# Paged attention: V gathered in whole rows into two sequence buffers

**Profiler page.** The page is one execution under the profiler, slowest core; times in us unless marked ns, Lnnn a source line. Parts: engine busy times, 40 slices in busy tenths (PEclk is TensorE's granted clock), DMA queues, the critical chain, the costliest instruction groups (busy, mean ns, idle before and its releaser), DMA issues.

```text
span 1237.0 us, 27562 instructions
## 1 busy us (share of the span) xinstructions
PE 1165.5 (94%) x7914; PEld 1001.0 (81%) x7914; DVE 844.2 (68%) x1861; ACT 811.9 (66%) x1823; POOL 717.9 (58%) x707
## 2 busy tenths in 40 slices
PE   2899998799998999999999999999998799999998
PEld 1467686578877999999999999999997777777763
DVE  5667886588823787777777777777876645555452
ACT  2366776688845888888888888888886622222210
POOL 0366779988820566676676666667666735534200
PEclk9899999999999999999999999999998999999999
DMA  8999757645565899989898989989994677776001
GB/s 339 414 409 366 279 157 233 209 154 156 191 175 145 271 310 331 326 292 331 295 325 301 325 292 317 316 286 309 320 312 139 231 249 252 265 240 185 4 1 68
DMA packets 216288, 312.93 MB, mean 253 GB/s; under 512 B 20420, under 2 KB 176836, under 8 KB 207108
## 3 DMA queue, kind: packets, MB, share of 16 engines
q1 hardware_dynamic: 189090, 224.34, 54.4%
q0 software_dynamic: 26240, 86.79, 20.4%
q10 hardware_dynamic: 866, 0.79, 0.2%
HBM read 265.57 MB, written 46.27 MB: 252 GB/s over the span
## 4 chain that ended last, share of the span: by engine, by line
PE 77%; POOL 7%; issue 4%; DVE 4%; DMA 3%; SPq 3%; ACT 2%; POOLq 0%; ACTq 0%; DVEq 0%
PE o_ps L1067 18%; PE s_ps L1030 16%; PE proj_ps L967 12%; PE acc L1121 12%; PE pt_ps L1045 9%; DMA w_sb<-w 2%; PE o_ps L1080 2%; PE acc L1157 2%; POOL straight L624 2%; PE l_ps L955 2%; POOL vt L614 2%; PE turn_ps L979 2%; DVE wo_lo L1410 2%; POOL rstd L629 2%; POOL meansq L626 1%
## 5 line engine op out<-in xcount | busy, mean ns | idle before, releaser
L614 POOL DMA_INDIRECT vt<-vcache,v_now x256 | 293.4, 1146 | 70.9 <-issue 64.1
L1067 PE MATMUL o_ps<-probs_t,vt 128*128 128x128 f32 x2048 | 271.5, 276 | 0.4 <-issue 0.3
L1373 DVE CUSTOM_DVE_ANT_0 probs<-s_ps,mask 128x544 f32<-128x544 f32 x256 | 184.0, 719 | 110.4 <-issue 108.9
L1067 PEld LDWEIGHTS o_ps<-probs_t,vt 128*128 128x128 f32 x2048 | 249.8, 192 | 0.8 <-issue 0.8
L880 ACT ACTIVATE probs_t<-pt_ps 128x512 f32<-128x512 f32 x256 | 152.1, 594 | 79.2 <-PE pt_ps L1045 78.8
L898 ACT ACTIVATE probs<-probs,low 128x544 f32<-128x544 f32 x256 | 190.4, 744 | 0.0
L1328 DVE TENSOR_TENSOR k_lo<-kt,k_hi 128x544 fp32r<-128x544 f32 x256 | 187.2, 732 | 1.7 <-ACT k_hi L837 1.7
L1030 PE MATMUL s_ps<-k_hi,q_hi 128*128 128x288 f32 (+1 forms) x512 | 169.6, 331 | 2.8 <-DVE low L1373 2.8
L837 ACT ACTIVATE k_hi<-kt 128x544 fp32r<-128x544 f32 x256 | 167.3, 655 | 0.0
L624 POOL TENSOR_TENSOR straight<-straight,crossed 128x512 f32<-128x512 f32 x80 | 113.8, 1422 | 89.4 <-DVE sumsq L1294 88.9
L967 PE MATMUL proj_ps<-w_hi,x1t_hi 128*128 128x512 f32 x384 | 158.3, 412 | 5.1 <-ACT square L868 2.5
(11 more groups left out here) (121 smaller groups left out, 2212.9 us busy)
## 6 DMA issues: line engine op xcount, KB each, us to landing
kt<-kcache SPq DMA_DIRECT2D x512, 128.0 KB
w_sb<-w SPq DMA_DIRECT2D x33, 1024.0 KB, 11.7
w_raw<-wqkv SPq DMA_DIRECT2D x22, 1024.0 KB, 5.8
qk_scratch<-staged SPq DMA_DIRECT2D x80, 256.0 KB, 3.4
q_raw<-qk_scratch SPq DMA_DIRECT2D x32, 512.0 KB
o_scratch<-o_sb POOLq DMA_DIRECT2D x30, 512.0 KB
inv_b<-inv_scratch SPq DMA_DIRECT2D x8, 1920.0 KB, 15.4
o_raw<-o_scratch SPq DMA_DIRECT2D x7, 2048.0 KB, 11.4
```

What stands on the lines that cost most here:

```text
L614: pool.indirect_dma_start(vt[:, k, j], None, vcache.rearrange("r (f n) -> (r f) n", f=HALVES), bass.IndirectOffsetOnAxis(ap=v_now[:, c, f ...
L1067: last = pe.matmul(o_ps[:, h, 0:P], vt[:, f, j, h * D:(h + 1) * D], probs_t[:, n % 2, j * P:(j + 1) * P], start=(j == 0), stop=False)
L1373: dve.tensor_tensor_reduce(probs[:, n % (2 * PER)], scores_ps, mask[:, n // HK % 2], -SCALE, 3e38, ALU.add, ALU.min, low[:, n % 4:n % 4 + 1])\
```

**Timings so far.**

| what | value |
|---|---|
| time, median of 3 runs | 1236.73 us (1236.55 to 1237.1) |
| the profiled execution's own time | 1238.66 us |
| its span in the profile | 1237.0 us |
| TensorE (PE) busy | 1165.5 us, 94% |
| VectorE (DVE) busy | 844.2 us, 68% |
| ScalarE (ACT) busy | 811.9 us, 66% |
| GpSimd (POOL) busy | 717.9 us, 58% |
| the 256 gathers of V on POOL | 293.4 us, 1146 ns each |
| mean granted TensorE clock | 0.992 |

**Reference program.**

```python
x = x + lora_of_each_sequence(x)
q, k, v = project(x)                       # 32 query heads, 8 kv heads, norm and rotary on q and k
kc = k_cache[block_table].reshape(bsz, L, HK, D)      # L = 512
vc = v_cache[block_table].reshape(bsz, L, HK, D)
k_all = concatenate([kc, k], axis=1)
v_all = concatenate([vc, v], axis=1)
scores = einsum('bqhd,bkhd->bhqk', q, k_all) * SCALE  # masked by the cached length
probs = softmax(scores)
o = einsum('bhqk,bkhd->bqhd', probs, v_all)
x = x + o @ Wo.T
x = x + per_subject_product(x)
x = x + base_and_expert_loras(x)
```

**Patch.** One gather now fetches 128 whole rows of 4 KB, all eight kv heads, so a sequence takes four gathers in place of eight. The buffer of V is divided into two sequence buffers in place of four half buffers, the space being the same, and there is one semaphore for each. In the projection the gathers stand in the first four of each eight units. In the loop of the attention the four gathers of the next sequence are issued in the first group of a sequence, once all products of the sequence before are done. The last sequence is gathered whole among the normalisations of the second group of the sequence before it. The load of the first output weights waits for the products of 62 groups in place of 61. The row numbers are no longer split into halves.

```diff
@@ -63,7 +63,7 @@
 Q_COLS = Q_BLOCKS * P
 SLOTS = NPP + 1
 HALVES, PER = 2, HK // 2
-UNITS_KEPT = 4
+V_KEPT = 2
 V_RING = 4
 K_KEPT = 4
 LATE = 2
@@ -144,11 +144,10 @@
         subject_sb = keep("subject_sb", [1, NB], I32)
         pages_all = keep("pages_all", [P, NB * NPP], I32)
         lens_f = keep("lens_f", [P, NB])
-        v_now = keep("v_now", [P, 2, HALVES * NCH], U32)
+        v_now = keep("v_now", [P, 2, NCH], U32)
         small = keep("small", [P, 8])
         minus_half, one, spare = small[:, 0:G], small[:, G:G + 1], small[:, G + 1:G + 2]
-        half_row = small[:, G + 2:G + 4]
-        v_rows = keep("v_rows", [P, NB * HALVES * NCH], U32)
+        v_rows = keep("v_rows", [P, NB * NCH], U32)
         lang_bias = keep("lang_bias", [P, NT, E])
 
 
@@ -199,7 +198,7 @@
             return stage_b.enter_context(nc.sbuf_tensor(name, shape, dt))
 
         kt01 = sb("kt01", [P, 2, SLOTS, HK * PSIZE])
-        vt = sb("vt", [P, UNITS_KEPT, NCH, PER * D])
+        vt = sb("vt", [P, V_KEPT, NCH, HK * D])
         vn = sb("vn", [P, 2, HALVES, D])
         q_raw = sb("q_raw", [P, 2, Q_COLS])
         q_hi = sb("q_hi", [P, 2, Q_COLS], F32R)
@@ -308,7 +307,7 @@
         s_vfirst = [sem(f"s_vfirst{i}") for i in range(2)]
         s_olast = sem("s_olast")
         s_vnew = [sem(f"s_vnew{i}") for i in range(2)]
-        s_v = [sem(f"s_v{i}") for i in range(UNITS_KEPT)]
+        s_v = [sem(f"s_v{i}") for i in range(V_KEPT)]
         s_khi = sem("s_khi")
         s_klo = sem("s_klo")
         s_qhi = sem("s_qhi")
@@ -549,7 +548,7 @@
             load_heads(0, 0, slice(NORMED - 2, NORMED))
             sp.wait_ge(s_invout, 16 * HALVES)
             load_inverse(0, 0)
-            sp.wait_ge(s_pv, PER * (GROUPS - UNITS_KEPT + 1))
+            sp.wait_ge(s_pv, PER * (GROUPS - HALVES))
             load_wo(0, 0)
             sp.wait_ge(s_o, HALVES * (NB - 1))
             sp.dma_start(o_dram[NB - 2], o_sb[:, 0].rearrange("d k n -> d (k n)")).then_inc(s_olast, 16)
@@ -605,16 +604,14 @@
             pool.memset(one[:, :], 1.0)
 
             def rows_of(b, c):
-                pool.tensor_copy(v_now[:, c], v_rows[:, bass.ds(b * HALVES * NCH, HALVES * NCH)])\
+                pool.tensor_copy(v_now[:, c], v_rows[:, bass.ds(b * NCH, NCH)])\
                     .then_inc(s_rows, 1)
 
-            def gather(c, f, j):
-
-                k = c * HALVES + f
-                pool.indirect_dma_start(vt[:, k, j], None, vcache.rearrange("r (f n) -> (r f) n", f=HALVES),
-                                        bass.IndirectOffsetOnAxis(
-                                            ap=v_now[:, c, f * NCH + j:f * NCH + j + 1], axis=0))\
-                    .then_inc(s_v[k], 16)
+            def gather(c, j):
+
+                pool.indirect_dma_start(vt[:, c, j], None, vcache,
+                                        bass.IndirectOffsetOnAxis(ap=v_now[:, c, j:j + 1], axis=0))\
+                    .then_inc(s_v[c], 16)
 
             def units(i):
                 for n in range(BODY):
@@ -633,7 +630,8 @@
                         if n == 0:
                             rows_of(b, b)
                             pool.wait_ge(s_rows, b + 1)
-                        gather(b, n // NCH, n % NCH)
+                        if n < NCH:
+                            gather(b, n)
 
             with pool.Fori(0, GROUP_ITERS - 1) as i:
                 units(i)
@@ -647,16 +645,15 @@
                 units(i)
 
             def new_columns(t, x):
-                k, y, z = TP // PER * t + x, x + UNITS_KEPT - 1, x + UNITS_KEPT
-                mine = TP // PER * t + y
-                fetch = not isinstance(mine, int) or UNITS_KEPT <= mine < GROUPS - 1
-                rows = z % HALVES == 0 and (not isinstance(mine, int) or mine + 1 < GROUPS)
+                k, b = TP // PER * t + x, TB * t + x // HALVES
+                whole = x % HALVES == 0
+                fetch = whole and (not isinstance(t, int) or 1 <= b < NB - 2)
+                rows = whole and (not isinstance(t, int) or b + 2 < NB)
                 if rows:
-                    for f in range(HALVES):
-                        pool.wait_ge(s_v[(z + f) % UNITS_KEPT], 16 * NCH * (2 * t + z // UNITS_KEPT))
+                    pool.wait_ge(s_v[x // HALVES % 2], 16 * NCH * (2 * t + x // (2 * HALVES) + 1))
                 if fetch:
-                    pool.wait_ge(s_rows, TB * t + y // HALVES + 1)
-                    pool.wait_ge(s_pv, PER * (mine - UNITS_KEPT + 1))
+                    pool.wait_ge(s_rows, b + 2)
+                    pool.wait_ge(s_pv, PER * k)
                 through = x % HALVES == 0 and (isinstance(t, int) is False or HALVES <= k < HALVES * (NB - 1))
                 if through:
                     pool.wait_ge(s_o, k)
@@ -674,16 +671,16 @@
                 pool.tensor_tensor(new_p[:, x % 2], columns, scale.to_broadcast([P, PER, PSIZE]), ALU.mult)\
                     .then_inc(s_newp, 1)
                 if through:
-                    b, c = TB * t + x // HALVES - 1, (x // HALVES - 1) % 2
-                    pool.dma_start(o_dram[bass.ds(b, 1)].rearrange("o d n -> (o d) n"),
+                    done, c = b - 1, (x // HALVES - 1) % 2
+                    pool.dma_start(o_dram[bass.ds(done, 1)].rearrange("o d n -> (o d) n"),
                                    o_sb[:, c].rearrange("d k n -> d (k n)")).then_inc(s_ostored[c], 16)
-                    pool.dma_start(vn[:, c], v_dram[bass.ds(b + 2, 1)].rearrange("o f h s d -> (o h s) f d"))\
+                    pool.dma_start(vn[:, c], v_dram[bass.ds(done + 2, 1)].rearrange("o f h s d -> (o h s) f d"))\
                         .then_inc(s_vnew[c], 16)
                 if rows:
-                    rows_of(TB * t + z // HALVES, z // HALVES % 2)
+                    rows_of(b + 2, x // HALVES % 2)
                 if fetch:
                     for j in range(NCH):
-                        gather(y // HALVES % 2, y % HALVES, j)
+                        gather((x // HALVES + 1) % 2, j)
 
             def tile(t):
                 for x in range(TP // PER):
@@ -707,12 +704,11 @@
                 for n in range(x * PER, x * PER + PER):
                     normalise(n)
                     early = n - FIRST_LATE
-                    if early < HK:
-                        if early == 1:
+                    if PER <= early < PER + NCH:
+                        if early == PER:
                             pool.wait_ge(s_rows, NB)
-                            pool.wait_ge(s_pv, PER * (GROUPS - UNITS_KEPT))
-                        if early % 2 == 1:
-                            gather(1, 1, early // 2)
+                            pool.wait_ge(s_pv, PER * (GROUPS - 2 * HALVES))
+                        gather(1, early - PER)
                     elif early in (HK + PER, HK + PER + 2):
                         pool.wait_ge(s_oin[0], 64)
                         half = slice(0, NORMED // 2) if early == HK + PER else slice(NORMED // 2, NORMED)
@@ -1055,16 +1051,17 @@
 
             def values(p, k, n, arrived):
 
-                f, h = n // PER % UNITS_KEPT, n % PER
+                c, hk, h = n // HK % V_KEPT, n % HK, n % PER
+                if hk == 0:
+                    pe.wait_ge(s_v[c], 16 * NCH * arrived)
                 if h == 0:
-                    pe.wait_ge(s_v[f], 16 * NCH * arrived)
                     if after_start(k):
                         pe.wait_ge(s_o, k)
                 if h == PER - 1:
                     pe.wait_ge(s_ntc, k + 1)
                 pe.wait_ge(s_ptc, p + 1)
                 for j in range(NCH):
-                    last = pe.matmul(o_ps[:, h, 0:P], vt[:, f, j, h * D:(h + 1) * D],
+                    last = pe.matmul(o_ps[:, h, 0:P], vt[:, c, j, hk * D:(hk + 1) * D],
                                      probs_t[:, n % 2, j * P:(j + 1) * P], start=(j == 0), stop=False)
                 last.then_inc(s_pv, 1)
 
@@ -1177,16 +1174,11 @@
 
             dve.wait_ge(s_const, 16 * N_CONST)
             dve.tensor_copy(lens_f[:, :], lens_all)
-            for f in range(HALVES):
-                dve.tensor_scalar(half_row[:, f:f + 1], token_no, float(HALVES), float(f), ALU.mult, ALU.add)
             dve.drain()
             for g in range(TB):
                 q = slice(SEQ * g, SEQ * g + SEQ)
-                for f in range(HALVES):
-                    rows = v_rows[q, :].rearrange("p (b f j) -> p b f j", f=HALVES, j=NCH)[:, :, f]
-                    table_of = pages_all[q, g::TB].rearrange("p (b j) -> p b j", j=NCH)
-                    dve.tensor_scalar(rows, table_of, float(PSIZE * HALVES), half_row[q, f:f + 1], ALU.mult,
-                                      ALU.add)
+                dve.tensor_scalar(v_rows[q, :], pages_all[q, g::TB], float(PSIZE), token_no[q], ALU.mult,
+                                  ALU.add)
                 dve.tensor_scalar(pos[q, :], lens_f[q, g::TB], token_no[q], None, ALU.add)
                 dve.tensor_copy(lang_f[q, :], lang_all[q, g::TB])
```

**Outcome.** Change in run time: -0.51%.

The change makes the kernel a little faster: 1231.77 us median of 20 runs (1227.85 to 1238.02) against 1237.34 us for the kernel before (20 runs, 1235.68 to 1242.59), 5.6 us less; the ratio is 0.9949, 95% interval 0.9935 to 0.9964.

A forecast was written before the change was run, and what follows sets the result against it. TensorE was taken to set the pace nearly everywhere, except POOL in the projection's first 16 gathers. Sum: 1236.7 - 9 + 3 (2 us waiting, 1 us output weights) = 1230.7 us; predicted 1231 us, 8 times in 10 between 1226 and 1238.

The forecast's parts named there:

- Nine microseconds in the projection: Projection, first 16 gathers: a unit with a gather costs 1.13 us too much; eight fewer gathers save 9 us.
- The assumption that a gather of 128 longer rows costs POOL as long as one of 128 short ones: Projection: condition of the 9 us gain, a gather of 128 longer rows taking POOL no longer than one of short rows.
- "I think that is enough" for V in the loop: Attention loop: about 15 us from buffer release to first product, in place of some 24 us for half the bytes, suffices.
- The forecast's strongest rival: Attention loop: DMA engines about 90% busy, 2 MB 1 us late in each of 30 sequences, 1258 us; slower: 0.13.
- Two microseconds of waiting for the last sequence: End of attention: last gather starts at 962.2 us, first product now needs it at about 965.5 us; 2 us of waiting.
- One microsecond for the output weights that load a group later: Last stage: output weights start to load one group, 9 us, later, which may delay it by about 1 us.

**Why the prediction was right, and where it was not.**

The forecast of 1231 us met the measured 1231.77 us, and its main step held. That the sum came out as well was luck: beside that step, a loss in the loop and a gain at the end, neither of which it foresaw, happened to cancel in the main.

**Nine microseconds in the projection: right, and the main cause of the outcome.** The forecast read from the chain that POOL set the pace while the first 16 gathers were issued, 4.33 us a unit against TensorE's 3.20, and counted 8 x 1.13 = 9 us for the eight that go. The first product with V came at 388.4 us in place of 397.4. With the first two sequences gathered in half rows again and all else changed, it came at 397.4 us and the kernel took 1239.0 us, so without this part the change is no gain. The trace places the gain too: TensorE gets ahead of the kernel before only over the eight units that lost their gather, and not over those that keep one. The assumption that a gather of 128 longer rows costs POOL as long as one of 128 short ones held as well: 1.06 against 1.07 us in that stretch.

**"I think that is enough" for V in the loop: wrong.** The forecast counted some 15 us from the release of a buffer to the first product and put no term for it into the sum. Sequences 0 to 27 became 7.75 us longer, 514.93 against 507.18 us; TensorE, which had not waited for V once, waited for it seven times in this stretch. The forecast had counted from the release to the product, but the transfer starts where POOL gets to it. POOL waits for the exponentials of the group, scales the new columns, issues a store and a load and copies row numbers first, and then needs 4.4 us from the first gather to the last: the last one has 8.24 us, while gathers took 7.4 us in the median and up to 10.1 us to land. Four half buffers gave the second half of a sequence, by the same reading of the kernel before, some 17 us (its last gather at 697.10 us, needed about half a sequence after 705.33 us), and with half rows a gather landed sooner too: 6.0 us in the median and 7.3 us at the most, in the kernel before with only its last four gathers moved. With the gathers moved ahead of the store and the load, 2.1 us earlier, the kernel took 1224.42 us. The forecast's strongest rival, every sequence 1 us late and 1258 us in all, had the right symptom, V late in the loop, at a quarter of its size: 7.75 of 30 us. It put it down to busy DMA engines; they are as busy with the gathers moved ahead (share 0.91 in both loops), and there V is in time.

For a single transfer that GpSimd issues the Trainium skill ("DMA: Bandwidth & Descriptors", section "Anatomy of one DMA — SWDGE (gpsimd) path") gives about 2.0 us and the bytes at 436 GB/s, which for 512 KB would be an estimate of 3.2 us. The trace differs: 4.5 us at the least and 7.4 us in the median, in a loop in which the DMA engines are about 90% busy. By that figure of the Trainium skill 8.24 us would have been ample; the measured landing times decide.

**Two microseconds of waiting for the last sequence: wrong in sign.** The forecast saw that the last gather would be needed sooner. TensorE did wait for it, 0.5 us. The forecast left the last gather at 962.2 us and placed the product at 965.5 us by a mean of 18.3 us a sequence; the kernel after issued that gather at 955.2 us, 7.4 us ahead of the product. It also missed what else lies there. Before, POOL had four gathers of half rows to issue, 5.0 us, ahead of the first late normalisation, and TensorE waited 2.8 us for that; in the kernel after they are gone. Sequences 28 to 31 took 74.1 us in place of 79.4 in the profiled executions. Moving only the wait of the last gathers gave nothing (1237.82 us); with half rows kept and the gathers spread among the normalisations the stretch took 74.5 us. Part of the 5.3 us was the clock of one execution: TensorE at 1.2 GHz (granted clock 0.50) for 6.8 us, from the end of its wait on. And the median with the gathers spread was 1237.7 us against 1238.6, inside its uncertainty. On the other side, with the gathers of the loop moved ahead the median lay 13.0 us under the kernel before; the projection's 8.75 us less the loop's 1.2 us in that kernel's trace leave 5.5 us for the rest. So how much of the 5.3 us a typical run has, and whether the four gathers are all of its cause, is not settled.

**One microsecond for the output weights that load a group later: wrong, nothing.** The first product of the last stage began 5.8 us after the end of the last product with V in both kernels (after 983.19 behind 977.4 us, before 989.78 behind 984.0 us).

So the trace's sum is -9.0 + 7.75 - 5.3 + 2.5 = -4.1 us, the last term being a difference that follows no edit (below), where the forecast had -9 + 3 = -6 us and the medians show -5.6 us.

**What to carry to other kernels.**

A prefetch's lead is counted from the start of its last transfer, as it stands in the issuing engine's queue, to the first use; the release of the buffer is only the earliest that it could be. When buffers become larger and fewer, look for what the issuing engine does between the release and the transfer, and move the transfer ahead of work that can wait: here that was worth more than the change itself. And an engine that is half idle over the span can still set the pace in one stretch, which only the chain of that stretch shows.

**What was not expected of the hardware.**

The last stage takes one of two lengths, 252.8 to 253.0 us in four of the six profiled executions and 255.5 to 255.8 us in two, whatever the change. VectorE's `o_lo` operation, 1.23 us by itself, meets there a multiplication on POOL of some 2.25 us. In the kernel after it started 0.26 us behind one; the timelines of POOL and VectorE after, and then before:

```profile
...
992.90 2.25 POOL L691 TENSOR_TENSOR o_raw<-o_raw,inv_b 128x960 f32<-128x960 f32 x1
...
993.16 3.07 DVE L1398 TENSOR_TENSOR o_lo<-o_raw,o_hi 128x1024 fp32r<-128x1024 f32 x1 [6.71 <-ACT wo_hi L916]
...
```

```profile
...
999.53 3.31 POOL L694 TENSOR_TENSOR o_raw<-o_raw,inv_b 128x960 f32<-128x960 f32 x1
...
999.50 1.23 DVE L1406 TENSOR_TENSOR o_lo<-o_raw,o_hi 128x1024 fp32r<-128x1024 f32 x1 [6.45 <-ACT wo_hi L920]
...
```

It took 3.07 us. In the kernel before the same operation started just ahead of POOL's and took 1.23 us, and POOL's took 3.31 us. Whoever comes second pays. In the other long stage `o_lo` started 0.2 us behind POOL's and took 3.15 us; in the other three short ones it started 1.25 to 2.0 us behind, when POOL's was nearly done, and took 1.4 to 2.1 us. VectorE is on the path there: over the whole execution TensorE waited for its next operation, `wo_lo`, 13.7 us in both long cases and 10.0 to 11.2 us in the four short ones. The Trainium skill ("SBUF — State Buffer", section "SBUF: two separate sides") states that VectorE and GpSimd share a port pair as an exclusive lock that goes to whichever starts first, for the whole instruction, where a VectorE operation has two inputs in SBUF, as `o_lo` has, and GpSimd's reads SBUF; these durations agree. That this alone makes the two lengths was read from the six traces and not tried, and with one trace of each kernel it is open whether a kernel keeps its length from one execution to the next.

Whole rows brought the DMA engines nothing. The page counts 24192 packets in POOL's queue after and 26240 before, 2048 fewer, all of them under 512 B; that is 16 for each of the 128 gathers that went. The data packets, of 4096 B in both kernels, are as many as before, and the queue's share of the engines' time went from 20.4% to 20.1%.
